# A decoder layer on one core: the first attention tiles' rotary products, keys and scores placed among the last scan groups, contexts read in place, attention steps in another order

## The diff under test

Four things are changed together.

- Rotary products and scores of the first tiles are placed earlier in each engine's order, among groups 2 and 3: `project_qk(0)` behind `channels_u(2)`, `project_qk(1)` behind `channels_u(3)`, the scores of tile 0 between the steps of group 3, with the evictions on ACT and the maxima on DVE to match. They use banks 0, 1 and 4, 5.
- The layer norms of tiles 0 to 2 and some steps of groups 1 to 3 change places on DVE; on ACT the table loads and tanh, exp and log of groups 2 and 3 do.
- Context tiles are read from `X` by PE, where DMAs copied each into a small buffer before (`context`, `value_context`); the values are laid out so that one ACT instruction evicts them, two before.
- The steps of the attention order their parts differently on PE, ACT, DVE and the DMA queue.

```diff
 # DMA queue (SyncE)
-            sp.wait_ge(ctx_in, 16)
-            sp.wait_ge(cv_full, sum(PE_CT))
-            context(0, 0)
-            value_context(0)
-            context(0, 1)
-            context(0, 2)
-            for c in range(2):
-                for b in range(2):
-                    keys(0, c, b)
-                    queries(0, c, b)
+            for b in range(2):
+                keys(0, 0, b)
+                queries(0, 0, b)
+            keys(0, 1, 0)
+            queries(0, 1, 0)
             maxima(0, 0, 0)
+            keys(0, 1, 1)
+            queries(0, 1, 1)
 
             def step(i, c, last=9):
-                if last > 3:
-                    context(i, c + 3)
                 maxima(i, c, 1)
-                if last > 1:
-                    value_context(2 * i + c + 1)
...
 # GpSimd
-            for j in range(2):
-                power(j + 1)
-                for n in (1, 0):
-                    rotate(n, j)
-                    split(n, j)
...
-            for j in range(2, NT):
+            for j in range(NT):
                 rotate(1, j)
                 split(1, j)
                 if j + 1 < NT:
                     power(j + 1)
                 rotate(0, j)
                 split(0, j)
+                if j == 1:
+                    pool.wait_ge(z_ok, CT * HALVES)
...
 # ScalarE
-            integers_x(3)
             silu(1)
+            act.preload_act_table(ACT.Exp)
+            integers_x(3)
+            decays(2)
+            scan_copies(2)
+            rotary(0)
+            rounded_z(1)
+            tanh_c(2)
             act.preload_act_table_set("natural_log_exp_and_others")
-            scan_inputs(2)
             exp_dt(3, 0)
             exp_dt(3, 1)
-            rounded_z(1)
             ln_dt(3, 0)
             ln_dt(3, 1)
             act.preload_act_table_set("silu_and_others")
             integers_z(1)
-            tanh_c(2)
             silu(2)
-            act.preload_act_table_set("natural_log_exp_and_others")
-            scan_inputs(3)
+            act.preload_act_table(ACT.Exp)
+            decays(3)
+            scan_copies(3)
+            rounded_z(2)
+            rotary(1)
+            tanh_c(3)
             act.preload_act_table_set("silu_and_others")
-            tanh_c(3)
-            rounded_z(2)
-            rotary(0)
             integers_z(2)
             silu(3)
-            act.preload_act_table(ACT.Exp)
             rounded_z(3)
             integers_z(3)
+            rotary(2)
...
-            rotary(1)
             maxima(0, 0, 0)
-            rotary(2)
...
                 exps(j, 0, 1)
                 values(i, c)
-                exps(j, 0, 0)
                 if not first:
                     weighted(j - 1, 1)
                 maxima(i, c, 1)
+                exps(j, 0, 0)
...
                 exps(j, 2, 1)
+                if last > 1:
+                    maxima(i, c + 1, 0)
                 exps(j, 2, 0)
                 weighted(j, 0)
-                if last > 1:
-                    maxima(i, c + 1, 0)
...
 # VectorE
             moments(0)
+            dve.wait_ge(xo_read, CT * HALVES + 2)
+            stats(1)
+            normalise(0)
             clip_dt(3, 0)
             clip_dt(3, 1)
             scans(2)
...
             scans(3)
-            normalise(1)
             dve.wait_ge(xo_read, CT * HALVES + 3)
             stats(2)
+            gates(3)
+            maxima(0, 0, 0)
             dve.wait_ge(n_st, 3)
-            gates(3)
             dve.wait_ge(x1n_ok, 2)
             moments(2)
+            maxima(0, 0, 1)
+            largest_z(3)
+            maxima(0, 1, 0)
             add_output(2)
-            largest_z(3)
+            maxima(0, 1, 1)
+            normalise(2)
+            maxima(0, 2, 0)
+            maxima(0, 2, 1)
             add_output(3)
+            maxima(0, 3, 0)
+            maxima(0, 3, 1)
...
 # TensorE
             channels_u(2, 0)
             channels_u(2, 1)
+            pe.wait_ge(in_att, 64)
+            project_qk(0)
             project_b(3, 0)
...
             channels_u(3, 1)
+            project_qk(1)
             project_c(3, 0)
             project_c(3, 1)
             back_z(2)
-            project_out(2)
+            pe.wait_ge(zq_ok, GT * (NG - 2))
+            pe.wait_ge(kone, 32)
+            scores(0, 0, 0, 0)
             tokens_h(3, 0)
             tokens_h(3, 1)
-            project_qk(0, 1)
+            scores(0, 0, 0, 1)
+            scores(0, 0, 1, 0)
+            project_out(2)
+            scores(0, 0, 1, 1)
             back_z(3)
+            scores(0, 0, 2, 0)
+            project_qk(2)
+            scores(0, 0, 2, 1)
             project_out(3)
+            maxima(0, 0, 0)
+            scores(0, 0, 3, 0)
+            scores(0, 0, 3, 1)
...
-                turned(i, c, 0, 1, last > 1)
                 if not first:
                     weigh(i, c - 1, 3, 0)
+                turned(i, c, 0, 1, last > 1)
                 values(i, c)
-                turned(i, c, 0, 0, last > 1)
                 if not first:
                     weigh(i, c - 1, 3, 1)
+                turned(i, c, 0, 0, last > 1)
                 maxima(i, c, 1)
                 turned(i, c, 1, 1, last > 1)
-                weigh(i, c, 0, 0)
                 if not first:
                     divide(j - 1, 1)
                 turned(i, c, 1, 0, last > 1)
-                weigh(i, c, 0, 1)
+                weigh(i, c, 0, 0)
...
```

More of the change, by code:

```diff
@@ L162, in decoder @@
                                                                               spare(al, 1)]
-        vst = [dtt[:, 2 * i:2 * i + 2].rearrange("p b (k h d) -> p b k h d", k=2, h=HEADS) for i in range(2)]
+        vst = [dtt[:, 2 * i:2 * i + 2].rearrange("p k (b h d) -> p k b h d", b=2, h=HEADS) for i in range(2)]
         tqk = taps[:, 0:2].rearrange("p n a t -> p n (a t)").rearrange("p n (r t) -> p n r t", r=2)
         rot = [taps[:, 2, 2 * i:2 * i + 2].rearrange("p a t -> p (a t)") for i in range(2)]
-        ctxt = [taps[:, 3, 2 * i:2 * i + 2].rearrange("p a t -> p (a t)") for i in range(2)]
-        ctxv = xmw[:, 3]
         x1n = xmw[:, 2]
@@ L515, in _ @@
                 split(0, j)
+                if j == 1:
+                    pool.wait_ge(z_ok, CT * HALVES)
+                    for i in range(2):
+                        for k in range(2):
+                            pool.memset(vst[i][:, k, :, :, HD + 1:32], 0.0).then_inc(vpad, 1)
+                            pool.memset(vst[i][:, k, :, :, HD:HD + 1], 1.0).then_inc(vpad, 1)
             pool.wait_ge(in_f[0], 16)
@@ L750, in values @@
                     act.wait_ge(pv_ok, 4 * (j - 2) + 4)
[L751 to L754, removed]
+                act.activation(vst[slot].rearrange("p k b h d -> p (k b h) d")[:, :, 0:HD],
+                               ps[:, 7, 0:D].rearrange("p (n d) -> p n d", d=HD), ACT.Copy).then_inc(v_read, 1)
             def maxima(i, c, b):
@@ L1069, in normalise, with maxima @@
                 dve.tensor_scalar(x1n, tile, nmv[:, 0:1], nrs[0][:], ALU.subtract, ALU.mult).then_inc(x1n_ok, 1)
+            def maxima(j, u, pair):
+                b, hg = u // 2, u % 2
+                if hg == 0 and pair == 0 and not (isinstance(j, int) and j < 1):
+                    dve.wait_ge(mt_full, 2 * (j - 1) + b + 1)
+                for e in range(2):
+                    dve.wait_ge(s_full, 16 * j + 4 * u + 2 * pair + e + 1)
+                    dve.tensor_reduce(mx[b][:, hg, :, 2 * pair + e],
+                                      ps[:, e, :].rearrange("p (q k) -> p q k", q=2), AX, ALU.max,
+                                      negate=True).then_inc(s_read, 1)
             norm(0)
@@ L1105, in _ @@
             ternary(3)
-            clips(1)
+            clip_dt(1, 0)
+            clip_dt(1, 1)
+            clip_b(1, 0)
+            clip_b(1, 1)
             convolve(1)
@@ L1117, in _ @@
             largest_x(3)
+            gates(1)
             scan_inputs(2)
-            gates(1)
             add_output(0)
+            largest_z(1)
             dve.wait_ge(xo_read, CT * HALVES + 1)
             stats(0)
-            largest_z(1)
             dve.wait_ge(n_st, 1)
             moments(0)
+            dve.wait_ge(xo_read, CT * HALVES + 2)
+            stats(1)
+            normalise(0)
             clip_dt(3, 0)
@@ L1137, in _ @@
             moments(1)
+            clip_b(3, 0)
+            clip_b(3, 1)
+            add_output(1)
+            normalise(1)
             scan_inputs(3)
-            add_output(1)
             largest_z(2)
             scans(3)
-            normalise(1)
             dve.wait_ge(xo_read, CT * HALVES + 3)
             stats(2)
+            gates(3)
+            maxima(0, 0, 0)
             dve.wait_ge(n_st, 3)
-            gates(3)
             dve.wait_ge(x1n_ok, 2)
             moments(2)
+            maxima(0, 0, 1)
+            largest_z(3)
+            maxima(0, 1, 0)
             add_output(2)
-            largest_z(3)
```

(225 more changed lines are left out.)

86 lines of the change are left out of this document (29 added, 57 removed).

## What the kernel has to compute

```python
x = x + scan_block(layernorm(x))        # 8-bit activations, ternary weights, conv of 4 taps,
                                        # decay and input by softplus/exp, cumulative products
                                        # and sums over 64 tokens, tanh gate, silu, projection
x = x + cross_attention(layernorm(x), ctx)
x = x + feed_forward(layernorm(x))      # fp8 products, gelu gate, hidden 1024

# cross_attention: channels are 64 (8 heads of 8), time is 256
q = Wq @ x + bq;  k = Wk @ c + bk;  v = Wv @ c + bv
q, k = rope(q), rope(k)
p = softmax(q @ k.T / sqrt(8))          # 256 x 256 for each of 8 heads
out = Wo @ (p @ v) + bo
```

## Where the time went without the edit

| | us |
|---|---|
| median of 3 runs | 298.59 (298.06 to 300.42) |
| the profiled execution's own time | 297.73 |
| its span in the profile | 295.9 |
| PE matmul busy in the span | 228.9 (77%) |
| DVE busy | 232.0 (78%) |
| ACT busy | 197.7 (67%) |
| POOL busy | 103.6 (35%) |
| mean granted TensorE clock | 0.908 of full |

### One profiled run, no edit

How to read it: one execution, slowest core, us unless ns; L and a number is a source line. 1 busy time by engine, 2 the same in 40 slices (tenths; PEclk the granted TensorE clock), 3 DMA queues, 4 the chain that set the end, 5 groups by cost and what they waited for, 6 DMA issues and landing times. The chain is left out here.

```text
span 295.9 us, 5848 instructions
## 1 busy us (share of the span) xinstructions
PE 228.9 (77%) x2090; PEld 122.8 (41%) x2090; DVE 232.0 (78%) x470; ACT 197.7 (67%) x291; POOL 103.6 (35%) x150
## 2 busy tenths in 40 slices
PE   0197467896576856648939999999999989978994
PEld 0153234543345434334222344444444343337993
DVE  4949986988798999985747698989898889445653
ACT  2549035459898997844117698888888878873562
POOL 6972991000050001274644080817263920020000
PEclk9997959999997999775555799999999999999999
DMA  7950000029004100001110111111111110000111
GB/s 224 400 184 1 0 0 2 1 70 355 0 3 144 54 0 20 0 4 47 27 50 20 38 59 39 54 46 54 44 53 44 45 37 21 3 0 2 35 55 53
DMA packets 14899, 16.96 MB, mean 57 GB/s; under 512 B 2569, under 2 KB 12953, under 8 KB 14873
## 3 DMA queue, kind: packets, MB, share of 16 engines
q1 hardware_dynamic: 14872, 16.62, 17.3%
HBM read 10.17 MB, written 1.05 MB: 38 GB/s over the span
## 5 line engine op out<-in xcount | busy, mean ns | idle before, releaser
L1159 DVE TENSOR_REDUCE mx<-ps 128x2 f16<-128x512 f32 x128 | 82.2, 686 | 13.4 <-PE ps L1584 11.5
L1584 PE MATMUL ps<-xpp 32*128 32x256 f16 x256 | 43.3, 302 | 4.5 <-DVE mx L1159 3.2
L768 ACT ACTIVATE xc<-ps 128x1024 f32<-128x1024 f32 x32 | 32.6, 1019 | 11.7 <-PE ps L1615 11.6
L479 POOL TENSOR_TENSOR taps<-taps,ropet 128x512 f32<-128x512 f32 x16 | 21.0, 1315 | 52.9 <-ACT taps L659 52.9
L1615 PE MATMUL ps<-xpp 32*128 32x256 f16 x256 | 27.2, 288 | 4.7 <-DMA xpp<-xpp 4.6
L1338 PE MATMUL ps<-W,xq 128*128 128x512 bf16 x96 | 23.9, 392 | 4.4 <-DVE dtt L977 2.8
L1632 PE MATMUL ps<-xc,dtt 128*32 128x256 f32 x256 | 22.2, 421 | 1.0 <-ACT cc L774 0.6
L1584 PEld LDWEIGHTS ps<-xpp 32*128 32x128 f16 x256 | 12.4, 95 | 19.3 <-DVE mx L1159 16.8
L768 ACT ACTIVATE pp<-ps 128x1024 f32<-128x1024 f32 x16 | 16.3, 1025 | 4.4 <-PE ps L1615 4.4
L768 ACT ACTIVATE al<-ps 128x1024 f32<-128x1024 f32 x16 | 16.2, 1014 | 3.0 <-PE ps L1615 2.8
L1270 DVE TENSOR_TENSOR uu<-ps,uu 128x1024 fp8e4<-128x1024 f32 x8 | 9.8, 1224 | 9.3 <-ACT uu L835 6.6
(11 more groups left out here) (173 smaller groups left out, 568.5 us busy)
## 6 DMA issues: line engine op xcount, KB each, us to landing
xpp<-xpp SPq DMA_DIRECT2D x96, 32.0 KB, 1.9
W<-w_x SPq DMA_DIRECT2D x1, 2048.0 KB, 12.3
W<-w_gate SPq DMA_DIRECT2D x1, 2048.0 KB, 7.6
X<-x_in SPq DMA_DIRECT2D x2, 512.0 KB, 4.5
W<-w_dt SPq DMA_DIRECT2D x1, 1024.0 KB, 7.7
W<-w_lin SPq DMA_DIRECT2D x1, 1024.0 KB, 10.1
X<-ctx_in SPq DMA_DIRECT2D x1, 1024.0 KB, 5.5
taps<-X SPq DMA_DIRECT2D x8, 128.0 KB, 2.0
```

The source lines that it names most:

```text
L479: pool.tensor_tensor(tqk[:, n], tqk[:, n], ropet[:], ALU.mult).then_inc(qk_add[n], 1)
L768: act.activation(pt[2 * u + q], ps[:, p:p + 2, :], ACT.Exp).then_inc(e_ok, 1)
L1159: dve.tensor_reduce(mx[b][:, hg, :, 2 * pair + e], ps[:, e, :].rearrange("p (q k) -> p q k", q=2), AX, ALU.max, negate=True).then_inc(s_re ...
L1584: yield pe.matmul(ps[:, g % 2, q * D:(q + 1) * D], qst[slot][head, b, hg, q * P:(q + 1) * P], kst[slot][head, b, hg, :], start=True, stop= ...
```

## Timing with the edit

The edit saved 2.5% of the run time.

| | before | changed |
|---|---|---|
| median of 4 runs, us | 298.32 (296.81 to 300.42) | 290.66 (290.06 to 291.73) |
| ratio to before, 95% interval | | 0.9746 (0.9707 to 0.9784) |
| profiled execution's own time, us | 297.73 | 291.73 |
| its span, us | 295.9 | 289.9 |
| VectorE (DVE) busy, us | 232.0 | 234.0 |

What follows compares the result with a forecast made beforehand. No single engine was taken as the bound, but waits in group 3's chain and tile 0's maxima standing nearly alone before attention. 298.6 less 7 (11 saved, 4 charged) less 2 in the steps gave about 289.5 us, range 282 to 297.

Steps and rivals of the forecast that it cites:

- The saving at the head: From tile 0's first row maximum to the first attention step: about 5 us in place of 16.4, 11 us off.
- The charge for the groups: In the chain to group 3's output sum: moved ScalarE work and row maxima make group 3 later, charged 4 us.
- The DMA of the maxima: Before the first transposed score, which waits 3.75 us for it: issued ahead of half of tile 1's keys, no separate size.
- The steps: In the attention steps: re-ordering gives a few tenths each, taken as 0.4 us over five steps, 2 us.
- The contexts read in place: In the attention's context reads: the copies taken away are off the path, with no saving counted.
- The rival: Group 3's delay equals the head's saving; new order costs 0.7 us in five steps: 302 us; slower by over 1%, 0.11.

## Review

### Why the prediction was right, and which of its terms were not

The forecast was 289.5 us, as 298.6 less 7 us ahead of the first attention step and less 2 us in the steps; 290.66 us was measured, inside the range. Direction and mechanism were right; the two terms that make up the 7 us were both mis-sized, and their errors partly cancelled. That the time came out so near is partly luck: ahead of the first step the traces give 3.6 us (5.0 in a second profile of the changed kernel) in place of 7, and the steps gave 2.6 us or more in place of 2.

The main cause of the measured outcome: tile 0's scores and row maxima no longer stand alone between the last group and the first attention step. With them put back there, together with the rotary products and the layer norm of tile 2, the kernel took 296.86 us in place of 290.66, 6.2 us more and 0.9966 of the kernel before with an interval that reaches 1. In the traces VectorE's idle time from group 2 to the first exponential of the attention fell from 15.2 to 8.8 us.

**The saving at the head was put at 11 us.** It was said that 16.4 us from the first maximum to the first step would shrink to about 5. From the end of the last output sum to the first exponential the traces show 17.13 us before and 3.62 after: 13.5 us less. Six of the eight pairs of maxima went in among the groups, as the forecast allowed (five or six), and the rest runs beside the DMA of the first ones.

**The charge for the groups was put at 4 us.** This term was the furthest off. Their end moved by 9.9 us (83.10 us after the first dt clip of group 2, against 73.19). VectorE's idle time in this stretch was read as room, 4.62 us of a window of 25; but it lay in waits of a chain that the new work lengthened (one wait of 3.98 us for TensorE above all), and the stretch still has 8.14 us of it (9.09 before). Of the 9.9 us, the traces give 4.7 to the early rotary products and what goes with them (77.87 against 73.19, with the scores and the products of tile 2 late) and 5.2 to the scores and the products of tile 2 in the tail. Of these, about 4 us lie where that one wait was, from the last largest_z to the output sum, now 8.00 us in place of 3.98: TensorE makes scores ahead of the last transposes (0.9 us), and scores and the rotary products of tile 2 ahead of the last output product (3 us, 2 of them the rotary products). The other part is two pairs of maxima, 1.28 us each, on VectorE ahead of the last largest_z, with an output sum moved out of their way. These parts were read from the traces, not tried one by one.

Most of the first 4.7 us was not seen at all: GpSimd's rotation of tiles 0 and 1 now runs at the same time as VectorE's scans, and stretches them. With that rotation cut to 8 of 256 columns, which leaves out part of the attention's input, the groups ended 3.9 us earlier and the kernel took 286.62 us against 290.25 beside it, 3.6 us that the change lost to this. In the kernel before, less of this was there: of the five kinds of instructions that were stretched by 4.3 us, one shows it (the product called da, 3.6 in place of 2.8 us).

**The DMA of the maxima, moved ahead of half of tile 1's keys, was counted in the saving.** The wait of 3.75 us ahead of the first transposed score is gone, but not by that order: with the DMA put behind the keys again the kernel took 291.52 us, 0.9 us up with runs that overlap, and the DMA was issued 0.26 us later. The keys themselves are earlier, and the queue had 4.8 us with nothing to issue (142.75 to 147.56).

**The steps were put at 2 us, 0.4 each in five.** With the new steps alone in the old kernel 2.6 us came off (295.19 us, ratio 0.9918, 0.9890 to 0.9946). In its trace 1.5 us lie between the first and the last division of the attention steps and 1.4 in the first step, which the forecast left out; how much of the 1.4 is the order and how much the higher granted clock of that step (0.70 against 0.62) is not shown. A full middle step of the changed kernel gave 0.17 us (13.80 against 13.97). Putting the old steps back into the changed kernel cost 4.2 us (294.85). Whether the steps are worth more in the changed kernel than in the old one stays open: the interval of the run with the old steps, 0.6% or 1.8 us to either side, is wider than the 1.6 us between the two.

**The contexts read in place were called off the path**, and nothing spoke against it: with the contexts copied and the values evicted as before, the new steps ran as fast, 94.78 us from first to last division against 95.09.

The rival was that the groups are delayed by as much as the head saves and that the new order costs 0.7 us in each of five steps. It had the sign of the steps wrong. Its other half was about as near as the forecast: the delay took 9.9 of the 13.5 us, which leaves 3.6 between the rival's 0 and the forecast's 7.

### What to carry to other kernels

An engine's idle time inside a dependent chain is not free room: here six pairs of maxima, 7.7 us of VectorE, went in with their scores and one tile's rotary products, and the chain became 5.2 us longer. So ask what each wait is for, charge most of the moved work against the chain, also on the engine that the wait is for, and look for the gain where the work stood alone. When work is moved so that GpSimd and VectorE run together, price VectorE's instructions by how they run beside GpSimd (a scan 2.25 us in place of 1.21 here), not by their mean in the old trace. Before crediting a new order on a queue, look whether the queue would be idle anyway.

### What the runs showed of the hardware

VectorE's scans and clips here wait for GpSimd's instructions inside their own duration, so no wait shows in the profile. From the timeline of the changed kernel:

```profile
104.39 1.41 POOL L456 TENSOR_TENSOR taps<-taps,ropet 128x512 f32<-128x512 f32 x1 [3.15 <-ACT taps L632]
104.65 2.25 DVE L991 TENSOR_TENSOR_SCAN hh<-uu,al 128x520 f32<-128x520 f32 x1
105.88 1.54 POOL L460 TENSOR_TENSOR taps<-taps 128x256 f32<-128x256 f32 x1
...
124.52 1.81 POOL L456 TENSOR_TENSOR taps<-taps,ropet 128x512 f32<-128x512 f32 x1 [5.25 <-ACT taps L632]
125.12 1.49 DVE L986 TENSOR_SCALAR al<-al 128x512 f32<-128x512 f32 x1
```

The scan takes 1.21 us by itself; here it takes 2.25 us and ends at 106.90, 1.1 us after GpSimd's product ended at 105.80. GpSimd's sum, started meanwhile, ends 0.52 us after the scan. The clip of `al`, 0.42 us by itself, takes 1.49 us and ends at 126.61, 0.28 us after the product beside it. From the timeline of the kernel with the narrow rotation:

```profile
106.41 1.22 DVE L996 TENSOR_TENSOR_SCAN hh<-uu,al 128x520 f32<-128x520 f32 x1
106.58 1.03 POOL L464 TENSOR_TENSOR taps<-taps 128x8 f32<-128x8 f32 x1
```

Here VectorE was first: its scan takes 1.22 us, and GpSimd's sum of 8 columns, 0.20 us elsewhere in this trace, takes 1.03 and ends with the scan (107.61 and 107.63). In these places the two take turns by whole instructions. The row maxima, read from the accumulators of TensorE, stay at 1.28 us a pair while GpSimd rotates (134.50 in the changed kernel, beside a product at 135.18).

The Trainium skill, "SBUF — State Buffer", section "Who interferes with whom", says of a pair of ports that VectorE and GpSimd share: "Whoever issues first gets the shared pair for the whole instruction; the other fully blocks". Among those that contend it names VectorE's instructions with two inputs in SBUF, against a GpSimd instruction that reads SBUF, and tensor_scalar in its modes with two ports; tensor_reduce on trn2 never does. The traces agree (2.25 against 1.21 us, 1.49 against 0.42 us, 1.28 us either way), but the tensor_reduce here reads TensorE's accumulators, so one over SBUF is not tried.
